# Two transformer layers with experts: another order of units in the first attention, normalizations on GpSimd

### What is the reference?

```python
x = x + L0_attn(layernorm(x))   # 16 heads of width 8
    # q, k, v = h @ W.T + b ; a1, a2 = softmax(q1 k1), softmax(q2 k2) ; exp(minimum(...)) gives lv
    # out = concat([a1 v1 - lv * a2 v2, a2 v2]) @ Wp.T + bp
x = x + L0_ffn(layernorm(x))    # 8 experts, top 2, capacity 1280, dropped rows have weight 0
x = x + L1_attn(layernorm(x))   # causal, 16 heads of width 64
x = x + L1_ffn(layernorm(x))    # 8 experts, top 4, plus a shared one
```

### What was edited?

The order is written out step by step. At most one unit of the shared bank stands in a step, right behind the `pv` matmuls (`beside`); the units without that bank stand at the step's end (`behind`). The low parts of queries and keys become a unit of their own, `low`. The `apply` units of stages p and r run on GpSimd. Before the loop, the first group's scores stand between the second batch's projections, all of the second group's scores precede the loop, and the second zero copy, the second ones and the fill of ones beside the values stand later. The last two groups take their heads in natural order.

```diff
+    def beside(b, at):
+        if at % 4 == 0:
+            return [("shift", 4 * b + at // 4 + 1)]
+        if at % 4 == 1:
+            return [("fin", 4 * b + at // 4 - 1)]
...
+        units = {2: [("at", b - 1)], 3: [("op", b - 1)], 6: [("v", b + 1)], 7: [("turn", b + 2)],
+                 10: [("rturn", b - 1)], 11: [("logits", "r", b - 1)], 14: [("q", b + 2)], 15: [("k", b + 2)]}
+    def behind(b, at):
...
+        if at % 4 == 1 and Gr + 1 < NG:
+            add("land", Gr + 1)
+        if at % 4 == 3 and Gr + 2 < NG:
+            add("parts", Gr + 2)
...
+            for when, unit in ((4, ("ln", "p", b + 2)), (5, ("apply", "p", b + 2)), (14, ("low", "q", b + 2)),
+                               (15, ("low", "k", b + 2))):
...
+            for when, units in ((4 if last else 7, [("ln", "r", p)]), (5 if last else 8, [("apply", "r", p)]),
...
     add("zero", 0)
+    for unit in (("ln", "p", 0), ("apply", "p", 0), ("ln", "p", 1), ("turn", 0), ("apply", "p", 1), ("q", 0),
+                 ("low", "q", 0), ("k", 0), ("low", "k", 0), ("turn", 1)):
+        add(*unit)
     for m in range(8):
...
     add("zero", 1)
...
     for kb in range(4):
         for unit in quarter(0, kb):
             add(*unit)
+        if kb < 2:
+            add("qk"[kb], 1)
+            add("low", "qk"[kb], 1)
     add("parts", 0)
     add("shift", 0)
     add("land", 0)
+    add("zero", 2)
+    add("ones", 1)
+    for kb in range(4):
         for unit in quarter(1, kb):
             add(*unit)
+        if kb < 2:
+            add("v", kb)
+    add("lam")
+    add("parts", 1)
...
+        def apply(stage, b):            # GpSimd
...
+            for t in range(4):
+                ins = G.tensor_scalar(dst[:, t, :], x[:, 4 * b + t, :], mv[:, t, 0:1], rstd[:, t:t + 1],
+                                      ALU.subtract, ALU.mult)
```

More of the change, by code:

```diff
@@ L112, in add @@
         units.append((kind, key))
[L114 to L126, removed]
     def stack(b):
@@ L172, in table @@
         yield
[L174 to L178, removed]
+    def beside(b, at):
[3 more added lines that the diff above has]
+            return [("fin", 4 * b + at // 4 - 1)]
+        if b == NB - 1:
+            return {2: [("at", b - 1)], 3: [("op", b - 1)], 6: [("rturn", b - 1)], 7: [("logits", "r", b - 1)],
+                    10: [("place", b - 1)]}.get(at, [])
+        units = {2: [("at", b - 1)], 3: [("op", b - 1)], 6: [("v", b + 1)], 7: [("turn", b + 2)],
+                 10: [("rturn", b - 1)], 11: [("logits", "r", b - 1)], 14: [("q", b + 2)], 15: [("k", b + 2)]}
+        return [u for u in units.get(at, []) if 0 <= u[-1] < NB and u != ("v", 1)]
@@ new lines, in behind @@
+    def behind(b, at):
+        Gr, p = 4 * b + at // 4, b - 1
+        last = b == NB - 1
+        if at % 4 == 1 and Gr + 1 < NG:
+            add("land", Gr + 1)
+        if at % 4 == 3 and Gr + 2 < NG:
+            add("parts", Gr + 2)
+        if b + 1 < NB:
+            for m, when in enumerate((0, 1, 2, 2, 3, 3, 4, 5)):
+                if when == at:
+                    add("stack", b + 1, m)
+        if b + 2 < NB:
+            for when, unit in ((4, ("ln", "p", b + 2)), (5, ("apply", "p", b + 2)), (14, ("low", "q", b + 2)),
+                               (15, ("low", "k", b + 2))):
+                if when == at:
+                    add(*unit)
+        if at in (9, 13):
+            add("clear", b, at // 4 - 2)
+        if b > 0:
+            if at == 1:
+                add("diff", p)
+            for when, units in ((4 if last else 7, [("ln", "r", p)]), (5 if last else 8, [("apply", "r", p)]),
+                                (8 if last else 12, [("likely", "r", p), ("top", "r", p)]),
+                                (9 if last else 13, [("chosen", "r", p), ("ahead", p)])):
+                if when == at:
+                    for unit in units:
+                        add(*unit)
+            if at == 15 and not last:
+                add("place", p)
+        if last:
+            if at == 10:
+                add("rows_at", p)
+            elif at in (11, 12):
+                for t in (0, 1):
+                    add("scatter", p, 2 * at - 22 + t)
+            elif at == 13:
+                add("table", 0)
+            elif at in (14, 15):
+                add("weights", at - 14)
+                add("rows", at - 14)
+        if b > 1:
+            if at == 0:
+                add("rows_at", b - 2)
+            elif 4 <= at < 8:
+                add("scatter", b - 2, at - 4)
@@ L180, in schedule @@
     add("zero", 0)
-    first, second, stacks = prep(0), prep(1), stack(0)
-    for part in (first, first, second, first, second, first, first, second):
-        next(part)
+    for unit in (("ln", "p", 0), ("apply", "p", 0), ("ln", "p", 1), ("turn", 0), ("apply", "p", 1), ("q", 0),
+                 ("low", "q", 0), ("k", 0), ("low", "k", 0), ("turn", 1)):
+        add(*unit)
     for m in range(8):
[L185 to L189, removed]
+        add("stack", 0, m)
@@ L190, in schedule @@
     add("zero", 1)
-    for x in stacks:
-        pass
+    for m in range(8, 16):
+        add("stack", 0, m)
     add("consts")
-    add("ones", 1)
-    add("late")
     for kb in range(4):
@@ L201, in schedule, with order_of @@
     add("land", 0)
-    for kb in range(2):
+    add("zero", 2)
+    add("ones", 1)
+    for kb in range(4):
         for unit in quarter(1, kb):
             add(*unit)
[L205 to L214, removed]
+        if kb < 2:
+            add("v", kb)
+    add("lam")
+    add("parts", 1)
+    def order_of(Gr):
+        return JS if Gr + 2 < NG else (0, 1, 2, 3)
     for Gr in range(NG):
@@ L218, in schedule @@
         for kb in range(4):
[L219 to L222, removed]
             before = (Gr, kb - 1) if kb else (Gr - 1, 3)
             four = quarter(Gr + 2, kb) if Gr + 2 < NG else []
-            if Gr == 0 and kb < 2:
-                four = quarter(1, kb + 2) + four
-            for n, j in enumerate(JS):
+            for n, j in enumerate(order_of(Gr)):
                 if n == 3:
-                    if 4 * g + kb in PREP_AT:
-                        next(work, None)
                     if before[0] >= 0:
-                        for i in JS:
+                        for i in order_of(before[0]):
                             add("pv", *before, i)
+                    if kb == 0 and Gr > 0:
+                        add("take", Gr - 1)
+                    for unit in beside(b, 4 * g + kb):
+                        if unit != ("fin", -1) and unit != ("shift", NG):
+                            add(*unit)
                 if n < 2:
                     add("exp", Gr, kb, j)
-                for unit in four[n * len(four) // 4:(n + 1) * len(four) // 4]:
+                for unit in four[n:n + 1]:
                     add(*unit)
@@ L240, in schedule @@
                     add("exp", Gr, kb, j)
[L241 to L275, removed]
+            behind(b, 4 * g + kb)
+            if Gr == 0 and kb == 1:
+                add("late", 0)
+            if Gr == 2 and kb == 1:
+                add("late", 1)
+    for j in order_of(NG - 1):
         add("pv", NG - 1, 3, j)
     add("take", NG - 1)
-    while rout:
-        route_step()
     half = [0]
@@ L376, in schedule, with beside_round @@
     add("warm")
-    def beside(k, b):
+    def beside_round(k, b):
         if k == 3 and b > 0:
@@ L468, in schedule @@
         if now:
-            beside(k, b)
+            beside_round(k, b)
         if old:
@@ L684, in program @@
     s_rstd = Signal(nc, "rstd", of("ln"))
-    s_norm = Signal(nc, "normed", of("apply"))
+    s_norm = Signal(nc, "normed", [k for k in of("apply") if k[0] in "pr"])
+    s_norm1 = Signal(nc, "normed1", [k for k in of("apply") if k[0] in "cd"])
     s_xb = Signal(nc, "x_plus_bias", of("turn"))
@@ L768, in stacked, with normed @@
         return a_st0.at(8) if Gr == 0 else a_st[b % 2].at(8 * (b // 2 + 1))
+    def normed(stage, b):
+        return (s_norm if stage in "pr" else s_norm1).at(stage, b)
     def st_done(b):
@@ L803, in begin, with late @@
             load(a_x[1], x[:, 4:8, :], xin[:, 4:8, :])
[L805 to L808, removed]
+        def late(n):
+            if n == 0:
+                SP.wait_ge(*stacked(0))
+                SP.wait_ge(*stacked(1))
+                load(a_x[2], x[:, B4(2), :], xin[:, B4(2), :])
+                return
+            for b in range(3, NB):
                 load(a_x[b], x[:, B4(b), :], xin[:, B4(b), :])
@@ L1072, in turn1 @@
         def turn1(b):
-            PE.wait_ge(*s_norm.at("c", b))
+            PE.wait_ge(*s_norm1.at("c", b))
             turned([xn[:, t, :] for t in range(4)], ("turn1", b))
@@ L1152, in rturn1 @@
         def rturn1(b):
-            PE.wait_ge(*s_norm.at("d", b))
+            PE.wait_ge(*s_norm1.at("d", b))
             turned([xs[0][:, t, :] for t in range(4)], ("rturn1", b))
@@ L1250, in zero @@
                 ACTE.wait_ge(*s_id.at("zrow"))
```

(53 more changed lines are left out.)

### What does the profiler show before the change?

How to read it: one execution, slowest core, us unless ns; L and a number is a source line. 1 busy time by engine, 2 the same in 40 slices (tenths; PEclk the granted TensorE clock), 3 DMA queues, 4 the chain that set the end, 5 groups by cost and what they waited for, 6 DMA issues and landing times.

```text
span 1715.2 us, 27706 instructions
## 1 busy us (share of the span) xinstructions
PE 1598.3 (93%) x9447; PEld 956.7 (56%) x9447; DVE 1163.4 (68%) x3621; ACT 951.1 (55%) x2422; POOL 752.7 (44%) x1237
## 2 busy tenths in 40 slices
PE   4789999998999899998999999999999999999998
PEld 2334333433337788885546565655656565657776
DVE  5679899987964377645776767677676767673322
ACT  2467777766774233333665656566565656564443
POOL 6213454444345655554444535354444534342221
PEclk9999999999999999999999999999999999999999
DMA  5545654463415655674000000000000000000000
GB/s 135 123 106 80 121 128 110 82 121 110 94 68 166 186 171 172 181 240 126 7 13 1 13 1 13 1 11 4 7 7 1 14 1 1 2 1 2 18 13 19
DMA packets 65984, 114.53 MB, mean 67 GB/s; under 512 B 13114, under 2 KB 32444, under 8 KB 65836
## 3 DMA queue, kind: packets, MB, share of 16 engines
q0 software_dynamic: 28608, 71.28, 18.5%
q1 hardware_dynamic: 36800, 40.69, 7.3%
q10 hardware_dynamic: 436, 0.79, 0.1%
HBM read 73.05 MB, written 39.78 MB: 66 GB/s over the span
## 4 chain that ended last, share of the span: by engine, by line
PE 64%; DVE 17%; ACT 5%; POOL 5%; DMA 4%; issue 4%; ACTq 0%; POOLq 0%; DVEq 0%
PE pS L1109 8%; PE bank L1139 7%; PE bank L1122 7%; PE bank L1095 6%; DVE mx L1511 5%; PE bank L1148 3%; PE bank L961 3%; PE pS L931 3%; PE bank L1088 3%; PE pS L1036 3%; PE pS L1037 3%; PE bank L1199 3%; PE bank L1051 2%; DMA dm<-xT 2%; PE bank L890 2%
## 5 line engine op out<-in xcount | busy, mean ns | idle before, releaser
L2074 POOL TENSOR_SCALAR ar<-ar,rd 128x512 f32<-128x512 f32 (+3 forms) x512 | 266.0, 540 | 380.7 <-DVE rd L1808 380.6
L1347 ACT ACTIVATE ar<-ar,nm 128x512 f32<-128x512 f32 (+3 forms) x512 | 285.5, 558 | 200.4 <-DVE nm L1799 200.4
L1511 DVE TENSOR_REDUCE mx<-pS 128x1 f32<-128x512 f32 x512 | 320.0, 681 | 50.1 <-PE pS L931 49.0
L1799 DVE CUSTOM_DVE_ANT_0 ar<-pS,maskf 128x512 f32<-128x512 f32 (+3 forms) x512 | 228.5, 483 | 29.3 <-PE pS L1109 29.0
L1272 ACT ACTIVATE ar<-bank 128x512 f32<-128x512 f32 x342 | 193.3, 594 | 90.2 <-PE bank L952 89.8
L931 PE MATMUL pS<-ar1r 64*128 64x512 f32 x512 | 209.9, 488 | 26.8 <-DVE mx L1511 18.7
L1122 PEld LDWEIGHTS bank<-identf,ar 128*128 128x128 f32 x1280 | 151.4, 141 | 119.6 <-issue 101.4
L1122 PE MATMUL bank<-identf,ar 128*128 128x128 f32 x1280 | 186.6, 275 | 6.7 <-ACT ar L1357 4.5
L931 PEld LDWEIGHTS pS<-ar1r 64*128 64x128 f32 x512 | 91.2, 196 | 172.4 <-DVE mx L1511 159.2
L1109 PE MATMUL pS<-ar 64*128 64x512 f32 (+3 forms) x1024 | 173.8, 458 | 0.0
L1139 PE MATMUL bank<-ar 128*64 128x512 f32 (+3 forms) x1024 | 165.9, 445 | 0.6 <-DVE ar L1815 0.6
(11 more groups left out here) (254 smaller groups left out, 2835.3 us busy)
## 6 DMA issues: line engine op xcount, KB each, us to landing
rows_in<-zrow SPq DMA_DIRECT2D x16, 1024.0 KB, 4.6
ar1r<-dk POOLq DMA_DIRECT2D x28, 256.0 KB, 8.1
dk<-xT SPq DMA_DIRECT2D x21, 256.0 KB
rows_out<-ar SPq DMA_DIRECT2D x35, 128.0 KB
dq<-xT SPq DMA_DIRECT2D x16, 256.0 KB, 2.9
ar1r<-dq POOLq DMA_DIRECT2D x14, 288.0 KB, 6.2
ar1r<-dq POOLq DMA_DIRECT2D x14, 256.0 KB, 4.8
x<-in_x SPq DMA_DIRECT2D x8, 256.0 KB, 4.3
```

The costliest lines, as they stand in the source:

```text
L1347: S.activation(p, p, ACT.Exp, bias=nm1[:, c:c + 1], scale=-1.0, accum_out=den1[:, c:c + 1]).then_inc(*s_e1.inc(u, a))
L1511: V.tensor_reduce(mx[Gr % 2][:, col:col + 1], bS[n % 3], AX.X, ALU.max, negate=True).then_inc(*s_mx.inc(Gr, c))
L1799: V.tensor_tensor_reduce(pr_[pi][:, 0:w], pS[u % 2][:, 512 * a:512 * a + w], maskf[:, 512 - w:512], -0.125, 3e38, ALU.add, ALU.min, accum_ ...
L2074: G.tensor_scalar(p, p, rd1[:, c + a:c + a + 1], 1.0, ALU.mult, ALU.mult).then_inc(*s_p1.inc(u, a))
```

### How long did it take before?

| | before |
|---|---|
| median of three runs | 1715.28 us |
| profiled execution | 1716.39 us, span 1715.2 us |
| mean granted TensorE clock | 0.989 of full |
| busy over the span | PE 93%, DVE 68%, ACT 55%, POOL 44% |
| busy in 160 to 220 us (60 us) | PE 54.49, DVE 54.17, ACT 43.55, POOL 25.99 |
| busy in 280 to 340 us (60 us) | PE 55.66, DVE 55.23, ACT 43.61, POOL 26.80 |
| busy in 80 to 100 us (20 us) | PE 14.75, DVE 11.47, granted clock 0.81 |
| busy in 500 to 520 us (20 us) | PE 18.74, DVE 7.42, ACT 15.65, POOL 13.59 |

### Did it help?

The edit cost 3.1% of the run time.

The changed kernel takes 1768.68 us (median of 8 runs, 1764.73 to 1771.41) against 1715.59 us before (8 runs): ratio 1.0306, 95% interval 1.0287 to 1.0326. It is 53.1 us slower, where 20 us faster was forecast.

A forecast was written before the change was run, and what follows sets the result against it. TensorE and VectorE were taken to share the bound, after a start-up in which TensorE mostly waits. Gains of 5.5 + 4 + 2 + 9 = 20.5 us took 1715.3 to 1694.8; predicted 1695 us, range 1683 to 1708.

The forecast's parts named there:

- strongest way to slower: Steady part: GpSimd, in order, holds maxima's parts and landings behind normalizations, 2.7 us a batch over seven batches; 1723 us, slower 0.06.
- no longer bunch at step ends: Steady part: the shared bank's units spread out, counted with GpSimd's normalizations in one gain of 9 us.
- the forecast's 9 us: Steady part: about half of the 18.0 us that score matmuls idle for VectorE's maxima comes back.
- Start-up: Before the steady part: 5.5 us from zero copy and ones, 4 from earlier scores and stacks, 2 from second-group scores; 11.5 us.
- The second zero copy: Start-up: this copy and the ones go behind the first group's maxima, freeing their transposition from waiting for GpSimd; 5.5 us.

### Why was the prediction wrong?

The change was forecast to win 20 us and lost 53.1 us (1715.59 to 1768.68). The main cause is GpSimd's normalizations standing in that engine's fixed order between TensorE and what it needs: with them put back on VectorE alone, the rest of the change kept, the kernel took 1736.62 us, 32 us less. The second cause is the unit of the shared bank right behind the values: with that unit at the step's end and the unit place moved out of step 15 as well, it took 1705.76 us, another 30.9 us less and faster than the kernel before. These differences add up to the loss by construction: 32 + 31 - 10 = 53 us, the 10 us being what is left of the change's gain in that last kernel.

- GpSimd was to take the normalizations, 14.3 us of VectorE's work, so that about half of the 18.0 us that the scores wait for VectorE would come back. The step that failed is the account: the sum has this saving and no term for TensorE's new waits for GpSimd. The saving itself was real. With the same move alone, in the old order, the scores' wait for VectorE fell to 10.5 us, and still that kernel took 1753.35 us, 36 us more than the kernel before. TensorE waited 5.1 us in a batch for the routing's rows: their normalization started 4.8 us late, behind a landing (the step that brings the maxima into the stacked queries) that waited for a DMA, and four tiles take 3.15 us on GpSimd and 1.11 us on VectorE. In the changed kernel such waits and the half clock around them cost the 32 us. VectorE runs dry in them: its busy time fell by 20.6 us, its idle time for want of scores rose from 42.6 to 84.0 us.
- Order or length? With the normalization left on GpSimd but moved ahead of that landing, and the scatters moved out of its way, the kernel took 1742.79 us, 26 us less than the change. So most of the 32 us was the place in the order, unless moving the scatters wins something by itself, which no run shows. The rest, 6 us against VectorE's normalizations, wasn't isolated; the first exponential comes 2.3 us later in that run and the last batch is 5.3 us longer, by its exponentials.
- The prediction had this danger as its strongest way to slower, at 1723 us and a chance of 0.06. The mechanism was right in part, both the size and the chance were far too low. It had the maxima's parts held behind normalizations, 2.7 us a batch and without consequences. In steps 7 and 8 TensorE waits 4.0 us a batch for GpSimd: 2.4 for the parts and 1.6 for the normalized rows themselves, which come late behind scatters and a landing. And in the wait of 3.5 us its clock falls to half, 1.2 GHz: the granted clock is 0.50 from 283.7 to 290.3 us. From 160 to 220 us it is 0.90, against 1.00 before and 1.00 with VectorE's normalizations. The Trainium skill's page "TensorE: Matmul & The Clock Gate" (The HAM clock gate) says that the clock knows two levels and that idleness brings the lower; the trace agrees at this wait, with eight value matmuls in 1.89 us after it and 1.07 us before it.
- That the shared bank's units "no longer bunch at step ends" was counted as a gain and was a loss of about 22 us. At the step's end, the fourth score lies between the values and the unit and gives VectorE work in the meantime. Right behind the values the unit makes one block without a score, 2.1 us in the step looked at; VectorE empties its three banks, and the next scores come faster than its 0.68 us each. The wait for maxima was 39.6 us with the unit behind the values and 11.4 us with it at the end, 60 to 500 us, both with VectorE's normalizations. GpSimd's normalizations add nothing to it: from 60 to 560 us it is 39.0 us in the changed kernel and 40.2 us with them back on VectorE. Even with the unit at the end a batch of the steady part takes 56.8 us, against 56.9 before: nothing tried here won the forecast's 9 us there.
- A cost that the prediction did not see: place, which uses the shared bank too, stands at the end of step 15 right behind the low part of the keys in the same bank, and TensorE waits 1.53 us for that each batch. With place alone moved the kernel took 1760.25 us, 8.4 us less, with intervals that just overlap.
- Start-up: forecast 11.5 us, by the trace 8.2 us at the first exponential of the second batch. The second zero copy left the path as forecast and the transposition of the maxima ran 6.2 us earlier; but the first turned score came 2.1 us later. The second group's scores and the lambda product stand ahead of it, and GpSimd's normalization brings the very first rows 2.1 us later; the prediction had no term for that. With the normalizations on VectorE the first exponential runs at 63.3 us (63.5 before, 65.6 in the changed kernel), and the gain at the second batch is 11.3 us. All of the gain shows in a first batch 10.3 us shorter and none of it ahead of the first turned score, where the forecast counted it, so that the size nearly fits is in part luck.
- The last batch lost 16.6 us: TensorE waits 4.19 us at once for the rows of the routing, normalized behind scatters, and the steps behind it run at half clock in part. With VectorE's normalizations this batch is 7.6 us shorter. The other 9 us are open. They stay in the new order without GpSimd's normalizations, 60.0 us in the fastest kernel against 49.4 before; there the granted clock is 0.50 from 492 to 516 us, a stretch that had the full clock before. What brings it down wasn't isolated.

### What carries over to other kernels?

Work moved to an idle engine is priced by when its consumer stands for it and by what lies ahead of it in that engine's order, above all by waits for DMAs; an average of 44% busy says nothing about it. Where two engines are both about 90% busy and are coupled by three buffers, a wait of either is lost to both, so the small units go where the producer has just filled the buffers, not into the stretch in which it fills none. Before an engine's saving is counted, find the wait that it would shorten in the same step and see that no new one comes ahead of it.

### What did the hardware show unexpectedly?

A normalization tile (128x128, a subtraction and a multiplication with two columns of numbers) took 0.79 us on GpSimd, while the scaling of a 128x128 tile by one column (and by 1.0) took 0.39 us on the same engine. Whether the second column, the subtraction or the separate output makes the difference, no run shows. The groups of GpSimd's instructions by form, of the changed kernel's whole span:

```profile
L2107 POOL TENSOR_SCALAR ar<-ar,rd 128x128 f32<-128x128 f32 x128 | 47.6, 387 | 0.0
...
L1948 POOL TENSOR_SCALAR xs<-x,ln_mv,ln_rs 128x128 f32<-128x128 f32 x32 | 25.2, 793 | 0.5
```

The Trainium skill's page "GPSIMD Engine Reference" (Engine selection) calls operations with one input roughly line-rate there. These rows differ: four such tiles take 3.15 us against 1.11 us on VectorE, and the measurement decides. VectorE's maxima took 681 ns each with the normalizations on either engine, so no slowdown of it by these normalizations on GpSimd shows.
